# Separate gathers for W1 and W2 of each expert slice in an attention and mixture-of-experts layer

### Which function is being tuned?

```python
x = layernorm(x + windowed_attention(x, w_qkv))          # 2 x 8192 tokens, 1024 wide
gate_probs = softmax(x @ Wg + bg)                         # 8 experts
topk_probs, topk_idx = top_k(gate_probs, 2)
topk_probs = topk_probs / sum(topk_probs)
h = gelu(x @ W1[e] + b1[e])                               # W1: 1024 x 4096 for each expert
y = h @ W2[e] + b2[e]                                     # W2: 4096 x 1024
x = layernorm(x + sum over the 2 chosen experts of topk_probs * y)
```

### What was edited?

Each slice's weights lie in two tensors, and W1 and W2 are gathered by requests with semaphores of their own. GpSimd asks for W1 of the next block once the first product of the unit is over, and for W2 after its second product, one turn of its loop later. TensorE waits for W1 ahead of the first product and for W2 ahead of the second. The first expert's plain loads are cut in the same way.

```diff
-    wfd = [inp(f"wf{s}", [NEXP * 128, SLW + (D if s == 0 else 0)]) for s in range(NSL)]
+    w1d = [inp(f"wfa{s}", [NEXP * 128, SLW // 2]) for s in range(NSL)]
+    w2d = [inp(f"wfb{s}", [NEXP * 128, SLW // 2 + (D if s == 0 else 0)]) for s in range(NSL)]
...
-    w_in = sems("w_in", NSL)
+    w1_in, w2_in = sems("w1_in", NSL), sems("w2_in", NSL)
...
+        def first_expert(s):
+            e.dma_start(out=slot[s][:, 0:4096], in_=w1d[s][0:128, :]).then_inc(w1_in[s], 16)
+            e.dma_start(out=slot[s][:, 4096:], in_=w2d[s][0:128, :]).then_inc(w2_in[s], 16)
+
         for s in range(3):
-            e.dma_start(out=slot[s], in_=wfd[s][0:128, :]).then_inc(w_in[s], 16)
+            first_expert(s)
...
             if b + 1 < NBLK:
-                e.wait_ge(y_done, 2 * n + 2)
+                e.wait_ge(h_done, n + 1)
+                e.indirect_dma_start(out=slot[s][:, 0:4096], out_offset=None, in_=w1d[s],
+                                     in_offset=bass.IndirectOffsetOnAxis(ap=wid[:, b + 1:b + 2], axis=0),
+                                     bounds_check=last_e, oob_is_err=False).then_inc(w1_in[s], 16)
+            if n and UNITS[n - 1][0] + 1 < NBLK:
+                b, s = UNITS[n - 1]
+                e.wait_ge(y_done, 2 * n)
                 if s == 0:
-                    e.wait_ge(y_kept, 2 * n + 2)
-                e.indirect_dma_start(out=slot[s], out_offset=None, in_=wfd[s],
+                    e.wait_ge(y_kept, 2 * n)
+                e.indirect_dma_start(out=slot[s][:, 4096:], out_offset=None, in_=w2d[s],
                                      in_offset=bass.IndirectOffsetOnAxis(ap=wid[:, b + 1:b + 2], axis=0),
-                                     bounds_check=last_e, oob_is_err=False).then_inc(w_in[s], 16)
+                                     bounds_check=last_e, oob_is_err=False).then_inc(w2_in[s], 16)
...
         def first_product(n):
             b, s = UNITS[n]
-            t.wait_ge(w_in[s], 16 * (b + 1))
+            t.wait_ge(w1_in[s], 16 * (b + 1))
...
         def second_product(n):
             b, s = UNITS[n]
+            t.wait_ge(w2_in[s], 16 * (b + 1))
             t.wait_ge(h_kept, n + 1)
```

More of the change, by code:

```diff
@@ L927, in make_in_maps @@
     for s in range(NSL):
-        wf = np.empty((NEXP, 128, SLW + (D if s == 0 else 0)), np.float32)
-        wf[:, :, 0:4096] = w1[:, :, :, s].transpose(0, 2, 1, 3).reshape(NEXP, 128, 4096)
-        wf[:, :, 4096:8192] = w2[:, s].transpose(0, 2, 1, 3).reshape(NEXP, 128, 4096)
+        common[f"wfa{s}"] = cont(w1[:, :, :, s].transpose(0, 2, 1, 3).reshape(NEXP * 128, 4096))
+        wf = np.empty((NEXP, 128, 4096 + (D if s == 0 else 0)), np.float32)
+        wf[:, :, 0:4096] = w2[:, s].transpose(0, 2, 1, 3).reshape(NEXP, 128, 4096)
         if s == 0:
-            wf[:, :, SLW:] = b2[:, None, :]
-        common[f"wf{s}"] = wf.reshape(NEXP * 128, -1)
+            wf[:, :, 4096:] = b2[:, None, :]
+        common[f"wfb{s}"] = wf.reshape(NEXP * 128, -1)
     common["cb"], common["cf"] = constants()
```

### Where does the old version spend its time?

One profiled execution on the slowest core, in us unless ns is written; L12 is line 12 of the kernel. 1 busy time (PEld: TensorE's weight loads), 2 busy tenths in 40 slices (PEclk: granted clock), 3 DMA queues, 4 the chain that ended last, 5 costly groups with the idle time before them and its releaser, 6 DMA issues.

```text
span 1737.5 us, 43102 instructions; the slowest of 8 cores (1692.0 to 1737.5 us)
## 1 busy us (share of the span) xinstructions
PE 1473.6 (85%) x16361; PEld 1074.9 (62%) x16361; DVE 775.1 (45%) x1236; ACT 655.9 (38%) x2004; POOL 529.1 (30%) x496
## 2 busy tenths in 40 slices
PE   5999899861699999997998998999999999999400
PEld 3666666641567777775775775777776777777300
DVE  1577777754244343432433433434343433344147
ACT  0477777870133233332332332323333333333127
POOL 2023333322333333332332332333333333322350
PEclk9999999965799999999999999999999999999755
DMA  9942122197137767689799798787877786100396
GB/s 161 170 99 50 50 50 50 38 163 129 33 75 148 147 129 155 140 168 180 127 169 181 134 183 159 141 148 140 155 135 154 148 145 113 32 14 26 121 345 248
DMA packets 72150, 223.89 MB, mean 129 GB/s; under 512 B 40544, under 2 KB 41552, under 8 KB 63504
## 3 DMA queue, kind: packets, MB, share of 16 engines
q0 software_dynamic: 57072, 175.43, 55.1%
q1 hardware_dynamic: 14880, 45.70, 7.5%
HBM read 1392.02 MB, written 33.03 MB: 820 GB/s over the span
## 4 chain that ended last, share of the span: by engine, by line
PE 74%; DMA 11%; DVE 5%; issue 4%; ACT 3%; DVEq 1%; POOL 1%; ACTq 0%; SPq 0%; POOLq 0%
PE ps_h L521 31%; PE ps_y L532 30%; DMA w<-wf,wid 5%; PE ps_f L407 5%; PE ps_f L412 3%; DMA x1t<-x1rows 2%; ACT probs L556 2%; DMA wA<-wv 2%; PE ps_t L448 2%; DMA xpre<-xr 2%; DVE nmax L670 2%; DVE ya L852 1%; PE ps_s L433 1%; PE ps_x L509 1%; ACT pT L564 1%
## 5 line engine op out<-in xcount | busy, mean ns | idle before, releaser
L596 ACT ACTIVATE hT<-ps_h,b1s 128x128 bf16<-128x128 f32 x1248 | 356.7, 368 | 821.6 <-PE ps_h L521 720.8
L833 DVE TENSOR_TENSOR y_acc<-ps_y,y_acc 128x512 f32<-128x512 f32 x546 | 377.3, 692 | 644.8 <-PE ps_y L532 637.2
L521 PE MATMUL ps_h<-xb,w 128*128 128x128 bf16 x3744 | 236.4, 223 | 26.1 <-DMA w<-wf,wid 26.1
L521 PEld LDWEIGHTS ps_h<-xb,w 128*128 128x128 bf16 x3744 | 225.1, 100 | 46.2 <-issue 29.2
L532 PE MATMUL ps_y<-w,hT 128*128 128x512 bf16 x936 | 228.6, 380 | 14.2 <-issue 12.4
L521 PEld LDWEIGHTS ps_h<-xb,wA 128*128 128x128 bf16 x3744 | 218.8, 98 | 27.4
L521 PE MATMUL ps_h<-xb,wA 128*128 128x128 bf16 x3744 | 228.1, 219 | 0.0
L532 PE MATMUL ps_y<-wA,hT 128*128 128x512 bf16 x936 | 222.2, 380 | 1.4 <-issue 1.4
L376 POOL DMA_INDIRECT w<-wf,wid x114 | 112.8, 990 | 328.0 <-PE ps_y L532 193.6
L376 POOL DMA_INDIRECT wA<-wf,wid x114 | 112.9, 990 | 250.5 <-PE ps_y L532 210.6
L556 ACT ACTIVATE probs<-ps_s,nmax 128x384 bf16<-128x384 f32 x256 | 146.5, 577 | 73.2 <-DVE nmax L670 72.0
(11 more groups left out here) (117 smaller groups left out, 1100.8 us busy)
## 6 DMA issues: line engine op xcount, KB each, us to landing
yrows<-y_acc SPq DMA_DIRECT2D x39, 512.0 KB
xpre<-xr SPq DMA_DIRECT2D x16, 512.0 KB, 3.9
out<-yb SPq DMA_DIRECT2D x16, 512.0 KB, 3.0
wA<-wf POOLq DMA_DIRECT2D x3, 2048.0 KB
xt_s<-xT POOLq DMA_DIRECT2D x9, 512.0 KB, 6.6
w<-wf POOLq DMA_DIRECT2D x2, 2048.0 KB
x1rows<-x1b SPq DMA_DIRECT2D x16, 256.0 KB, 2.3
wB<-wf POOLq DMA_DIRECT2D x2, 2048.0 KB
```

Source lines behind the costliest of these rows:

```text
L521: mm = t.matmul(ps_h[n % 2][:, fc, :], slot[s][:, 512 * dc + 128 * fc:512 * dc + 128 * fc + 128], xb[:, b % RX, dc, :], start=(dc == 0), s ...
L596: a = s.activation(out=hT[:, n % 3, fc, :], in_=ps_h[n % 2][:, fc, :], func=AF.Gelu, bias=b1s[:, b % RB, 4 * sl + fc:4 * sl + fc + 1])
L833: v.tensor_tensor(out=acc, in0=ps_y[:, 2 * (n % 2) + dh, :], in1=acc if s else slot[0][:, SLW + 512 * dh:SLW + 512 * dh + 512], op=ALU.add ...
```

### How fast was the old version?

| | |
|---|---|
| time before, median of 3 runs | 1751.38 us (1743.32 to 1874.67) |
| time of the profiled execution | 1739.01 us |
| span of its slowest core (core 5) | 1737.5 us |
| spans of all cores | 1692.0 to 1737.5 us |
| TensorE matmul busy | 1473.6 us (85%) |
| VectorE, ScalarE, GpSimd busy | 775.1 (45%), 655.9 (38%), 529.1 us (30%) |
| software DMA queue | 57072 packets, 175.43 MB, 55.1% of the 16 engines' span |
| chain that ended last | PE 74%, DMA 11%, VectorE 5%, issue 4%, ScalarE 3% |

### Faster or slower?

| | before | after |
|---|---|---|
| median of the runs | 1748.22 us (1743.32 to 1874.67, 4 runs) | 1800.92 us (1786.14 to 1872.15, 4 runs) |
| profiled execution, slowest core | 1737.5 us (core 5) | 1784.5 us (core 3) |
| median core of cores 0 to 3 | 1707.8 us | 1764.4 us |
| median core of cores 4 to 7 | 1722.4 us | 1669.7 us |

The account below looks back on a forecast made before the run. TensorE was taken to bound the expert stage, at 3.52 us a unit. Shorter waits (18 us) plus restarts (5 us) made 23 us, less 3 for requests: 20 us off, to 1730 us, range 1703 to 1755.

Parts of the forecast that it names:

- The unit sets the pace, 3.52 us: Expert stage: TensorE sets the time, one unit (both products of one slice) every 3.52 us.
- the change can only touch the waits for weights: Expert stage: only TensorE's nine waits for slices, 30.8 us, and the slow restarts behind the longer ones can change.
- W1's wait vanishes, W2's shrinks: TensorE's waits: W1, asked for 3.5 us earlier, costs none; W2 is needed 3.5 us later, each wait shrinking about 2.5 us.
- 18 us and 5 us of slow restarts: Expert stage: some 18 us of shorter waits, plus roughly 5 us of first products at half speed after a gather.
- GpSimd's second request fits: GpSimd: two requests of 0.99 us take about 2 of a unit's 3.52 us, fitting narrowly with row gathers on top.
- The term that the sum gave it, 3 us: Sum of the forecast: 3 us of the gain lost to the second request per slice on GpSimd.
- Doubling the empty gathers: Queues: most gathers move nothing; doubling their requests costs at most some per cent of queue time.
- The strongest way to the other side: GpSimd falls behind, added packets lengthen busy stretches, weight waits double: 1785 us; slower by over 2% got 0.08.

### Why was the prediction wrong?

The forecast was 1730 us, 20 us faster. Measured was 1800.92 us as median; the ratio says 2.3% slower, with an interval from 1.7 to 2.9%.

The main cause: GpSimd's requests for gathers, standing in a row, hold TensorE up on some cores, here on cores 0 to 3. The change puts two requests where there was one, so that once a block, with the gathers of rows and bias, four to six stand back to back, 1.26 us apart; there TensorE creeps on by one to five matmuls at a time. On the slowest core this was 69.4 us of idle matmul time in the expert stage, plus stretches at 1.2 GHz behind it (a product of 2.73 us for 1.79), some 20 to 30 us by an estimate from the granted clock (0.97 to 0.98 in windows of 100 us, where a spared core had 1.00). That it is the row of requests was shown by leaving the weights alone: the kernel before with four empty gathers a block in a row took 1895.1 us, with the same four spread over four units 1760.0 us, against 1741.7 us without them. Two small gathers a block, added to the row of the kernel before, made it 4.5% slower.

Point by point:

- *The unit sets the pace, 3.52 us, and the change can only touch the waits for weights.* The first half held. The second is the step that failed: on half of the cores the change touched TensorE itself, at moments when it waited for nothing that the profile shows.
- *W1's wait vanishes, W2's shrinks; 18 us and 5 us of slow restarts come back.* The direction was right and could be seen on cores 4 to 7. On core 5 the waits for weights fell from 30.8 to 8.2 us, 22.6 us for the 18 said (with the two more small gathers a block in the kernel before, on the chip on which the change ran, that core still waited 32.2 us). The shares were not as said: 5.2 us of waits for W1 stayed and only 3.0 for W2, so that the total came close in part by luck. Those four cores took 1663 to 1671 us where the kernel before, in a run on the same chip, took 1692.5 to 1731.9, 21 to 62 us less: there the gain was rather under-sized. With both requests at the old place they took 1678 to 1717 us: part of the gain comes from asking early.
- *GpSimd's second request fits: 2 us of a unit's 3.52.* It fitted as work: half a slice landed 27.15 us after its request on core 5, against 30.96 for a whole one before, and the slow cores waited for weights 0.7 us at most. The term that the sum gave it, 3 us, was the wrong one. A request was priced by the time that it takes GpSimd, and its cost fell on TensorE: over 100 us on core 3, if it is set against core 5 of the same execution (1784.5 and 1669.6 us), of which the idle time and the lower clock are 90 to 100.
- *Doubling the empty gathers costs at most some per cent of queue time.* It held: 102000 packets for 57072, and 1028 us of the queue's time for 957.
- *The strongest way to the other side: GpSimd falls behind and the weights come later.* The side was right, the mechanism not. The weights came earlier, and TensorE was slow where nothing was awaited.

The profile before held a hint: on its core 5, 40 matmuls of the second product waited 13.1 us for "issue", in most blocks and about 4 us behind the start of the request for rows, where three or four requests stood in a row. Core 7 had 9.4 us of it, the other cores 0.2 at most. That trace is most likely of the second chip: core 5 is its slowest, and in all seven runs on the chip of the change it was core 1. A line of idle time that nothing releases, on some cores and not on others, was worth a question before a change that multiplies the requests.

One rival is a TensorE that starves for instructions, which would look alike. The Trainium skill, "Runtime: NRT & Kernel Launch", section "Instruction fetch mechanics", says that each sequencer refills its instruction memory by itself, in blocks of 256 instructions. The trace agrees: 139 packets of 16 KiB on the instruction queue after and 138 before, for 32722 matmuls and weight loads. That the count is the same says nothing about their timing, but the trace has that too. On core 3, packets start at 812.7 and 832.9 us and none between, while TensorE broke off at 818.8 and ran without gaps again from 823.0; in 23 of its 33 idle stretches no such packet was under way. There it isn't the arrival of instructions that ends the stretch.

What isn't known is by what path GpSimd's requests reach TensorE, and what makes a core open to it: it was cores 0 to 3 on one chip and cores 4 to 7 on another, for the same data. On the first chip, with the change but without the bias gathers from the ninth block on, cores 4 and 5 had 35.9 and 19.3 us of it too, most of that late in the stage. The Trainium skill, "DMA: Bandwidth & Descriptors", section "SWDGE vs HWDGE vs iDMA", says that GpSimd writes the descriptors of each of its transfers into rings in SBUF, while those of SyncE and ScalarE are made by hardware. That a request which moves nothing costs GpSimd as much as another (1.00 and 0.99 us) agrees with work that doesn't depend on the data moved; no run here shows that those writes are what reaches TensorE.

### What carries over to other kernels?

Count the indirect requests that can stand in a row on GpSimd, not only their sum. On the cores that were open to it, rows of four lost TensorE 0.5 us each in the kernel before and 0.9 us with the change, rows of five or six 2.3 us, shorter rows nothing there. Cutting a transfer into two adds a request even where it moves nothing; if it is worth it, place the other requests elsewhere first. And look at every core: the change was good for four of them by 20 us and more, and the slowest core hid that.

### What did the runs show of the hardware?

- A row of indirect requests on GpSimd slows TensorE's issue with all operands there, to one to five matmuls at a time with 0.3 to 1.2 us between, also where the requests move nothing. Idle matmul time for "issue" on one open core: 13.1 us with three or four requests in a row once a block, 69.4 us with four to six (the change), 57.7 us with five or six (two small ones added to the kernel before), 108.2 us with six (four empty ones between two for weights) in one place and the old four in another, 15.1 us with the same empty ones apart.
- It mostly meets one half of a chip and spares the other (medians of 1764.4 and 1669.7 us in one execution), and which one differed between two chips. It isn't bound to the half: in one run cores 4 and 5 had 35.9 and 19.3 us of it beside 22 to 36 us on cores 0 to 3.
- A gather of half a slice, of a whole slice and of nothing take GpSimd the same 0.99 to 1.00 us.
